# Decoder layer: the seven 256x256 projections from fp32 matmuls to three rounded-fp32 products of two-part operands

## The edit

Each weight matrix is loaded into a buffer that is used later for something else, and split once into two fp32r parts: ScalarE copies it with rounding (hi), VectorE subtracts (lo). The same is done with the operands made on the chip: the turned layer norms and the turned attention output are rounded by ScalarE from PSUM, and VectorE writes the rest; of the context, ScalarE rounds and GpSimd writes the rest. Each fp32 matmul becomes three fp32r matmuls of the same shape: hi x hi, hi x lo, lo x hi. To make room, the score buffers shrink from 8 and 8 tiles to 5 and 4, `xn2` shares its buffer with `xb` and `kf` with `ex`; the load of `xb` now waits for the turn of `xn2`, the load of the context only for its split. Nominal times in the list are set anew, and a step that waits for a bank now pushes later feed-forward steps back with it.

```diff
+    for n in range(7):
+        t = -11.5 + 0.7 * n if n < 3 else -5.5 + 1.4 * n
+        put(0, "split", n, scalar=t, vector=t + 1.68)
...
-            wq, wk, wv, wo = (sb(n, [P, C, D]) for n in ("wq", "wk", "wv", "wo"))
-            xwq, xwk, xwv = (sb(n, [P, C, D]) for n in ("xwq", "xwk", "xwv"))
+
+            wq, wk, wv, wo = (sb(n, [P, 2, C, D], F32R) for n in ("wq", "wk", "wv", "wo"))
+            xwq, xwk, xwv = (sb(n, [P, 2, C, D], F32R) for n in ("xwq", "xwk", "xwv"))
+            split = (wq, wk, wv, wo, xwq, xwk, xwv)
+            ctx_in = sb("ctx_in", [P, C, T])
...
-            xn1, xn2 = x_in, sb("xn2", [P, GB, D])
-            xn1T, xn2T, ctxs = (sb(n, [P, C, T]) for n in ("xn1T", "xn2T", "ctxs"))
+            xn1, xn2 = x_in, xb
+            xn1T, xn2T, ctxs = (sb(n, [P, 2, C, T], F32R) for n in ("xn1T", "xn2T", "ctxs"))
...
-            qf, kf = sb("qf", [P, C, T]), sb("kf", [P, C, T])
+            qf, kf = sb("qf", [P, C, T]), ex
...
-            NL, NX = 8, 8
+            NL, NX = 5, 4
...
-            oT = sb("oT", [P, C, S])
+            oT = sb("oT", [P, 2, C, S], F32R)
+            whole = [t.rearrange("p a b s -> p (a b s)")[:, n * C * D:(n + 1) * C * D].rearrange("p (c d) -> p c d", c=C)
+                     for t, n in ((att_x, 0), (att_x, 1), (att_x, 2), (att_x, 3), (xn3, 0), (xn3, 1), (x2, 0))]
...
-                for dst, src, n in ((wq, wqT, "wq"), (wk, wkT, "wk"), (wv, wvT, "wv")):
-                    eng.dma_start(dst[:, :, :], src.rearrange("(c p) o -> p c o", p=P)).then_inc(weights[n], 16)
...
                     elif step == "load_xb":
                         if g > 0:
-                            eng.wait_ge(x1_done, GB * g)
+                            eng.wait_ge(xn2_turned, g)
                             eng.dma_start(xb[:, :, :], x[GB * g:GB * g + GB].rearrange("b s d -> s b d")).then_inc(xb_loaded, 16)
                     elif step == "load_ctx":
-                        wait_count(eng, xk_psum, g)
-                        wait_count(eng, xv_psum, g)
-                        eng.dma_start(ctxs[:, :, :], ctxT.rearrange("(c p) t -> p c t", p=P)[:, :, T * g:T * g + T])\
+                        wait_count(eng, ctx_done, g)
+                        eng.dma_start(ctx_in[:, :, :], ctxT.rearrange("(c p) t -> p c t", p=P)[:, :, T * g:T * g + T])\
                            .then_inc(ctx_loaded, 16)
...
+                    elif step == "ctx":
+                        eng.wait_ge(ctx_hi, g + 1)
+                        eng.tensor_tensor(ctxs[:, 1, :, :], ctx_in[:, :, :], ctxs[:, 0, :, :].bitcast(F32), ALU.subtract)\
+                           .then_inc(ctx_done, 1)
...
-                        eng.activation(xn1T[:, :, :], halves(pbank(step, g)), ACT.Copy).then_inc(xn1T_done, 1)
+                        eng.activation(xn1T[:, 0, :, :], halves(pbank(step, g)), ACT.Copy).then_inc(xn1T_hi, 1)
+                    elif step == "split":
+                        eng.wait_ge(*((weights[("wq", "wk", "wv")[g]], 16) if g < 3 else (weights["late"], 16 * 6)))
+                        eng.activation(split[g][:, 0, :, :], whole[g], ACT.Copy).then_inc(split_hi, 1)
+                    elif step == "ctx":
+                        eng.wait_ge(ctx_loaded, 16 * g + 16)
+                        wait_count(eng, xk_psum, g)
+                        wait_count(eng, xv_psum, g)
+                        eng.activation(ctxs[:, 0, :, :], ctx_in[:, :, :], ACT.Copy).then_inc(ctx_hi, 1)
...
+                def rest(parts, whole):
+                    return eng.tensor_tensor(parts[:, 1, :, :], whole.rearrange("p (c t) -> p c t", c=C),
+                                             parts[:, 0, :, :].bitcast(F32), ALU.subtract)
...
+                        eng.wait_ge(split_hi, g + 1)
+                        eng.tensor_tensor(split[g][:, 1, :, :], whole[g], split[g][:, 0, :, :].bitcast(F32), ALU.subtract)\
+                           .then_inc(split_done, 1)
+                    elif step == "ln1T":
+                        eng.wait_ge(xn1T_hi, g + 1)
+                        rest(xn1T, pbank(step, g)[:, :]).then_inc(xn1T_done, 1)
+                    elif step == "ln2T":
+                        eng.wait_ge(xn2T_hi, g + 1)
+                        rest(xn2T, pbank(step, g)[:, :]).then_inc(xn2T_done, 1)
+                    elif step == "o_turn":
+                        eng.wait_ge(oT_hi, GB * g + n + 1)
+                        rest(oT, pbank(step, g, n)[:, 0:D]).then_inc(oT_done, 1)
...
+                PARTS = ((0, 0), (0, 1), (1, 0))
+
                 def project(step, g, w, src, done):
 
                     wait_pbank(eng, step, g)
                     for m in range(C):
                         for c in range(C):
-                            mm = eng.matmul(pbank(step, g)[:, m * T:(m + 1) * T], w[:, c, m * P:(m + 1) * P], src[:, c, :],
-                                            start=(c == 0), stop=(c == C - 1))
+                            for i, j in PARTS:
+                                mm = eng.matmul(pbank(step, g)[:, m * T:(m + 1) * T], w[:, i, c, m * P:(m + 1) * P], src[:, j, c, :],
+                                                start=(c + i + j == 0), stop=(c == C - 1 and i == 1))
                     mm.then_inc(done, 1)
 
                 def values(step, g, w, src, done):
@@ -793,8 +835,9 @@
                     wait_pbank(eng, step, g)
                     for b in range(GB):
                         for c in range(C):
-                            mm = eng.matmul(pbank(step, g)[:, b * D:(b + 1) * D], src[:, c, b * S:(b + 1) * S], w[:, c, :],
-                                            start=(c == 0), stop=(c == C - 1))
+                            for i, j in PARTS:
+                                mm = eng.matmul(pbank(step, g)[:, b * D:(b + 1) * D], src[:, i, c, b * S:(b + 1) * S], w[:, j, c, :],
+                                                start=(c + i + j == 0), stop=(c == C - 1 and i == 1))
                     mm.then_inc(done, 1)
...
-                            eng.wait_ge(weights["wq"], 16)
+                            eng.wait_ge(split_done, 1)
                         eng.wait_ge(xn1T_done, g + 1)
                         project(step, g, wq, xn1T, q_psum)
...
-                            mm = eng.matmul(pbank(step, g, n)[:, 0:D], oT[:, c, :], wo[:, c, :], start=(c == 0), stop=(c == C - 1))
+                            for i, j in PARTS:
+                                mm = eng.matmul(pbank(step, g, n)[:, 0:D], oT[:, i, c, :], wo[:, j, c, :],
+                                                start=(c + i + j == 0), stop=(c == C - 1 and i == 1))
```

More of the change, by code:

```diff
@@ L34, in decoder_layer_program @@
     QUARTER = TURN / 88
-    EARLY = ((0, 1.15), (28, 1), (66, 1.3), (110, 1.91))
+    EARLY = ((0.03, 1.15), (28, 1), (66, 1.3), (110, 1.89))
     STRETCH = 2.2
@@ L53, in steady @@
             put(at, step, g, n, stretch, **slots)
[L55 to L65, removed]
+        steady("load_x", sync=-22.31)
+        steady("ln1_stats", vector=-18.35, gpsimd=-17.15)
+        steady("ln1", vector=-12.82)
+        steady("ln1T", tensor=-9.57, scalar=-8.99, vector=-8.43)
+        steady("q", tensor=-7.63, scalar=-6.79, vector=-5.41)
+        steady("k", tensor=-5.28, scalar=-4.43, vector=-3.18)
+        steady("k_heads", vector=-2.97)
+        steady("v", tensor=-3.96, vector=-0.11)
+        steady("load_xb", sync=3.4)
+        steady("bias", gpsimd=7.2)
+        steady("load_ctx", sync=2.67)
+        steady("ctx", scalar=7.03, gpsimd=8.72)
         for b in range(GB):
-            steady("lin_scores", b, tensor=-0.73 + 4.6 * b)
+            steady("lin_scores", b, tensor=-0.86 + 4.6 * b)
         for n in range(NU):
-            u = 0.32 + 1.07 * n
-            steady("lin_copy", n, scalar=u + 0.02, gpsimd=u - 0.41)
+            u = 0.29 + 1.09 * n
+            steady("lin_copy", n, scalar=u + 0.16, gpsimd=u - 1.05)
         for b in range(GB):
@@ L73, in decoder_layer_program @@
                 if early:
-                    u = 3.37 + 5.4 * b + 2.64 * h
+                    u = 2.15 + 5.4 * b + 2.64 * h
                 else:
-                    u = 4.37 + 6.89 * b + 0.01 * h
+                    u = 4.18 + 7.01 * b + 0.02 * h
                 steady("lin_sums", 2 * b + h, tensor=u + 0)
[L78 to L87, removed]
+            steady("lin_out", b, scalar=u + 1.76)
+            u = 7.2 + 4.71 * b
+            steady("lin_turn", b, tensor=u - 0.36, vector=u + 0.67)
+            steady("o_turn", b, tensor=u + 0.87, scalar=u + 3.31, vector=u + 2.62)
+            steady("project", b, tensor=u + 4.06, vector=u + 4.76, gpsimd=u + 5.91)
+            steady("ln2", b, vector=u + 6.4)
+        steady("ln2T", tensor=18.18, scalar=19.21, vector=19.72)
+        steady("xq", tensor=21.97, scalar=22.28)
+        steady("xk", tensor=16.88, scalar=21.89)
+        steady("xv", tensor=12.39, scalar=20.27)
         for b in range(GB):
-            steady("max", b, tensor=23.14 + 2 * b)
```

(86 more changed lines are left out.)

## What the kernel has to compute

```python
x = x + attn(layernorm(x), Wq, bq, Wk, bk, Wv, bv, Wo, bo)     # phi(q) (cumsum of phi(k) v) / (phi(q) cumsum of phi(k)), then @ Wo.T + bo
x = x + xattn(layernorm(x), ctx, ctx, xWq, xWk, xWv)           # softmax(q k.T / 4) v, 16 heads of 16
x = x + ffn(layernorm(x))                                      # silu(t(x, w1)) * t(x, w2); gelu(t(h, h1)); gelu(t(h, h2)); t(h, w3)
# t(x, w) = (x @ w.T) * s with w in {-1, 0, 1}; widths 256 -> 1024 -> 1024 -> 1024 -> 256
# Wq, Wk, Wv, Wo, xWq, xWk, xWv are 256 x 256, fp32
```

## Where the time went without the edit

| | |
|---|---|
| time, median of 3 (range) | 1169.59 us (1168.13 to 1170.18) |
| the profiled execution's own time, its span | 1171.52 us, 1169.7 us |
| granted TensorE clock, mean | 0.988 |
| busy: PE, PEld, DVE, ACT, POOL | 1127.3, 907.8, 600.8, 593.3, 341.8 us |
| chain that ended last, by engine | PE 89%, DVE 4%, ACT 3%, issue 2%, POOL 1% |
| DMA | 148.56 MB, mean 127 GB/s |

### Profiler output for the unedited kernel

One profiled execution on the slowest core, in us unless ns is written; L12 is line 12 of the kernel. 1 busy time (PEld: TensorE's weight loads), 2 busy tenths in 40 slices (PEclk: granted clock), 3 DMA queues, 4 the chain that ended last, 5 costly groups with the idle time before them and its releaser, 6 DMA issues.

```text
span 1169.7 us, 24358 instructions
## 1 busy us (share of the span) xinstructions
PE 1127.3 (96%) x9666; PEld 907.8 (78%) x9666; DVE 600.8 (51%) x1381; ACT 593.3 (51%) x1014; POOL 341.8 (29%) x378
## 2 busy tenths in 40 slices
PE   4887999999999999999999999999999999999997
PEld 3666878787787878878788887878878787778886
DVE  2546753458435565545654565455754457534521
ACT  2345554635548364474546546364563836445532
POOL 3434250222604144041430515113250223400300
PEclk8889999999999999999999999999999999999999
DMA  3234554335323443234333263322542244333742
GB/s 113 64 116 130 181 172 153 101 120 177 115 81 115 139 150 124 94 109 163 111 126 113 81 194 108 128 91 95 181 137 81 96 152 155 109 116 114 251 150 73
DMA packets 62498, 148.56 MB, mean 127 GB/s; under 512 B 5936, under 2 KB 21424, under 8 KB 62384
## 3 DMA queue, kind: packets, MB, share of 16 engines
q1 hardware_dynamic: 58928, 135.44, 34.7%
q10 hardware_dynamic: 3456, 11.54, 3.1%
HBM read 130.17 MB, written 28.31 MB: 135 GB/s over the span
## 4 chain that ended last, share of the span: by engine, by line
PE 89%; DVE 4%; ACT 3%; issue 2%; POOL 1%; DMA 0%; SPq 0%; ACTq 0%; POOLq 0%; DVEq 0%
PE bank L956 37%; PE bank L941 10%; PE bank L787 9%; PE bank L839 8%; PE bank L971 5%; PE bank L796 5%; PE bank L812 5%; PE bank L897 3%; PE bank L779 2%; PE bank L821 2%; DVE xn L632 1%; PE bank L832 1%; PE bank L889 1%; ACT L614 1%; PE bank L914 1%
## 5 line engine op out<-in xcount | busy, mean ns | idle before, releaser
L492 POOL TENSOR_TENSOR att_l<-att_l,cst 128x512 f32<-128x512 f32 x128 | 167.0, 1321 | 338.1 <-ACT att_l L554 338.0
L956 PE MATMUL bank<-hidden_b,weight_ring 128*128 128x512 f32 x1024 | 264.7, 403 | 0.0
L956 PE MATMUL bank<-hidden_a,weight_ring 128*128 128x512 f32 x1024 | 264.0, 403 | 0.0
L956 PEld LDWEIGHTS bank<-hidden_a,weight_ring 128*128 128x128 f32 x1024 | 186.0, 188 | 40.7 <-issue 4.4
L956 PEld LDWEIGHTS bank<-hidden_b,weight_ring 128*128 128x128 f32 x1024 | 184.9, 188 | 41.3 <-issue 3.8
L614 ACT ACTIVATE hidden_full<-bank,columns_sb 128x512 f32<-128x512 f32 x128 | 88.2, 689 | 170.6 <-PE bank L956 170.0
L941 PE MATMUL bank<-hidden_b,weight_ring 128*128 128x512 f32 x512 | 140.4, 411 | 0.0
L503 POOL TENSOR_TENSOR hidden_a<-hidden_full,hidden_a 128x512 fp32r<-128x512 f32 x64 | 82.6, 1295 | 171.4 <-ACT hidden_a L609 171.4
L749 DVE TENSOR_TENSOR hidden_b<-hidden_full,hidden_b 128x512 fp32r<-128x512 f32 x64 | 45.2, 706 | 124.2 <-ACT hidden_b L620 124.2
L941 PEld LDWEIGHTS bank<-hidden_b,weight_ring 128*128 128x128 f32 x512 | 91.8, 188 | 18.6 <-DMA weight_ring<-weights_scratch 0.3
L554 ACT ACTIVATE att_l<-bank 128x512 f32<-128x512 f32 x128 | 72.9, 616 | 52.9 <-PE bank L839 52.9
(11 more groups left out here) (98 smaller groups left out, 1692.8 us busy)
## 6 DMA issues: line engine op xcount, KB each, us to landing
weight_ring<-weights_scratch SPq DMA_DIRECT2D x160, 512.0 KB, 3.3
weights_scratch<-in_h ACTq DMA_DIRECT2D x16, 512.0 KB, 4.6
xn3T_scratch<-hidden_b SPq DMA_DIRECT2D x16, 512.0 KB, 5.7
weight_ring<-weights_scratch SPq DMA_DIRECT2D x32, 256.0 KB, 2.6
weight_bits<-in_h SPq DMA_DIRECT2D x32, 256.0 KB, 3.8
x_in<-in_x SPq DMA_DIRECT2D x16, 256.0 KB, 3.9
xb<-in_x SPq DMA_DIRECT2D x16, 256.0 KB, 3.9
ctxs<-in_ctxT SPq DMA_DIRECT2D x16, 256.0 KB, 3.6
```

Of the source, the lines that this page charges most:

```text
L492: eng.tensor_tensor(slot, slot, causal.rearrange("p (o s) -> p o s", o=1).broadcast_to([P, 4, S]), ALU.mult)\
L956: mm = eng.matmul(pbank(step, g, n)[:, :], ring[:, slot, kk * P:(kk + 1) * P], src[:, part, kk, :], start=(kk == 0 and part == 0), stop=(k ...
```

## Measured

The edit saved 2.7% of the run time.

The changed kernel takes 1138.75 us (median of 4 runs, 1136.68 to 1139.79) against 1168.97 us for the kernel before in the same comparison: a ratio of 0.9729 (95% interval 0.9707 to 0.9752), about 31 us less. The profiled execution took 1139.79 us, with a span of 1137.9 us and a mean granted TensorE clock of 0.990.

A forecast was written before the change was run, and what follows sets the result against it. The prediction took TensorE as the bound, its projections' length deciding: about 15 us saved over 112 projections, less 3 us at the start, leaves 12, so 1158 us, range 1138 to 1182.

The forecast's parts named there:

- What bounds it: Whole kernel: TensorE bounds it, busy for 96% of the span and 89% of the chain that ended last.
- What an fp32 projection costs: Projections on TensorE: 8 fp32 records take 1.70 us, 2.65 with four feed-forward matmuls less 0.95 for those.
- What an fp32r matmul of 256 columns costs: New projection matmuls on TensorE: estimated at 0.131 us each, 24 ns of it fixed, so 1.57 us for a projection.
- the term of 15 us: Projections on TensorE: 0.13 us less for each of 112, about 15 us saved.
- The other reading: Projections on TensorE: 256 columns cost half of 512, 0.119 us a matmul, which would save 31 us.
- The start and the longer chains: Kernel start, without feed-forward matmuls as filler: layer norm rests, seven weight splits and late weights cost an estimated 3 us.
- The late weights: Kernel start: ScalarE, working in order, has to wait for late weights while 113 GB/s move; part of the 3 us.
- The weight load as the pace: Projections: 188 ns loads make a matmul 0.16 us, 25 us lost, about 1197 us; slower in all had 0.27.

## Review

### Why the prediction got the direction and missed the size

**The main cause.** The change makes the kernel about 31 us faster because three fp32r matmuls of 256 columns hold TensorE for less time than one fp32 matmul of them, and TensorE sets the time. Doubling the fp32 matmuls of the kernel before gave TensorE 190.2 us more work for 448 of them, 0.425 us each; a fourth product in the changed kernel gave it 51.2 us more for 448, 0.114 us each (the starts of such matmuls in the trace are 0.117 us apart). One matmul replaced saves 0.425 - 3 x 0.114 = 0.082 us, and 448 of them 36.6 us; TensorE's busy time fell by 37.1 us. Of that, 5.3 us came back as idle time. Nearly all of the gain, 30.6 us, lies behind the first feed-forward matmul, where the granted clock was 1.00 before and after.

**What bounds it: right.** The prediction took TensorE for the bound and its work for the time. With the new order, buffers and splits kept, but fp32 matmuls again, the kernel took 1172.9 us, as long as before (ratio 1.0016, 1.0002 to 1.0030); with fp32r matmuls alone put into the kernel before, each three times with the same operands and a constant tile in the place of the weights and the context, it took 1141.2 us, as little as the changed kernel. So TensorE's matmuls of the projections account for the gain, and the rest of the change is worth 2 us either way.

**What an fp32 projection costs: right.** It was read as 1.70 us, from the distance between the start of a projection and the end of the four feed-forward matmuls behind it, less what these cost in a long row. The doubled matmuls confirm it: 4 x 0.425 = 1.70. The eight records of one start 0.216 us apart, which gives 1.73.

**What an fp32r matmul of 256 columns costs: this step failed.** The kernel before had such matmuls only with 512 columns: sixteen in a row took 3.80 us, 0.2375 each, 24 ns more than the 213 ns in which 512 columns stream at 2.4 GHz. The prediction had two readings for 256 columns, 0.119 us if the cost goes by the columns, and 0.131 if the 24 ns are a fixed cost of each matmul, and it took the second without a row that decided between them. The measured 0.114 us (0.117 by the starts in the trace) is 7 to 10 ns above the 107 ns of streaming 256 columns: the 24 ns do not stand for each matmul. Not even each of the sixteen has them: the first two start 0.34 us apart, the fifteen from there on take 0.231 each, 18 ns above streaming, and the trace of the kernel before showed that already. So a projection takes 1.37 us, not 1.57, and the term of 15 us was really 37. The other reading, which the prediction named (31 us saved), was near in the matmul's price; that its 31 us are also the measured gain is luck, as that is 37 us less what came back as idle time. The forecast of 1158 us, 12 us less than before, was too cautious by 19; the measured 1138.75 us lies at the low end of its range.

The Trainium skill, in "TensorE: Matmul & The Clock Gate", section "Back-to-back issue gap", gives for the isolated distance of two matmuls at the full clock their columns divided by 2.4 GHz and 2.5 ns more; an estimate by that rule is 109 ns for 256 columns and 216 for 512. The matmuls here are not isolated, as each has a weight load of its own: their 114 to 117 ns and 231 ns lie 5 to 8 and 15 ns above it, and the measurement decides. In "FP8 and Floating Point Precision", section "TensorE Precision Notes", it says that a true fp32 matmul makes four passes through the array; the doubled matmuls agree, with 425 ns each against 4 x 107 = 427.

**The start and the longer chains: near in the sum, not in the way told.** The prediction put 3 us there, for roundings, rests and weight splits at the start, where no feed-forward matmuls fill the gaps, and for ScalarE held up by late weights. In the measured times the rest of the change, with fp32 matmuls, costs 2.0 us. In the traces it costs more at the start and gives some back later. With fp32 matmuls the first feed-forward matmul starts at 121.6 us with the rest of the change and at 117.0 us without it, and what follows is 2.8 us shorter; with fp32r matmuls it starts at 115.7 us with the rest and at 107.8 us without it, and what follows is 7.8 us shorter; the attention work ahead of it is the same. So TensorE's saving shortens the start too (121.6 to 115.7 us with the rest of the change in both), but in the changed kernel the new work takes nearly all of that back: its start is 1.2 us shorter than before. The late weights were not the reason: ScalarE waited for a weight once, for 0.9 us. TensorE's waits for a turned operand went from 2.4 to 5.2 us in total, since VectorE's rest now comes behind ScalarE's copy, and a wait of 3.8 us for GpSimd's masked scores is new. Each start is that of one traced execution, at a granted clock from 0.88 (before) to 0.95 (fp32r matmuls alone), so these microseconds are rough. A part of the new idle time comes with the shorter matmuls themselves: with those alone, without any split, TensorE's idle time rose from 42.4 to 48.2 us.

**The weight load as the pace: did not come about.** The strongest way to a slower kernel was that a load with a mean of 188 ns sets the distance of the matmuls. The mean of a group of them is still 189 ns in the changed kernel, and its matmuls, each with a load of its own, follow each other after 117 ns. Here the length of a load's record did not tell how often one could start.

**What stays open.** Why 512 columns cost 18 ns and 256 columns 7 to 10 ns above their streaming time was not tried, nor why the first two records of that row lie further apart. What gives back behind the start what the new work costs at it was not found. With fp32 matmuls the new order and buffers are 2 us slower than the old, with fp32r matmuls 2 us faster (1138.75 against 1141.2 us, intervals overlapping); how splits, order and buffers share in that was not separated, and the fp32r matmuls alone ran at a mean granted clock of 0.992 to 0.993, the changed kernel at 0.988 to 0.990.

### What to carry to other kernels

When a matmul is exchanged for several of another kind, look for its price in a pair of groups that begins and ends with the same kinds of neighbours: the distance between starts alone puts a part of one group on the next. In a long row leave out the first distance, which here was 0.34 us against 0.231. Where two readings of an unmeasured shape are left, as a fixed cost or one by columns, the forecast should stand between them, or its range be centred on both. Where TensorE has work in every gap, time that it saves is time saved: behind the first feed-forward matmul 31.4 us less work made the kernel 30.6 us shorter, also at the price of much more work on the other engines (46 us on VectorE, 24 on GpSimd and 12 on ScalarE, which with the fp32 matmuls kept made the kernel 2 us slower). Where it waits for them, at the start, 5.7 us less work bought 1.2.

### What the runs showed of the hardware

- A 256-column fp32 matmul held TensorE for 0.425 us, a 256-column fp32r matmul for 0.114 us, by the busy time that 448 more of them added, at a mean granted clock of 0.99 (2.4 GHz is 1): a ratio of 3.7, so three products paid and a fourth did not. With four products the kernel took 1.4% longer than the kernel before (1188.4 against 1170.9 us): 4 x 0.1143 = 0.457 us exceed 0.425.
- Fifteen 512-column fp32r matmuls in a row took 3.46 us, 0.231 each, in both kernels: about twice the 0.114 to 0.117 us of half the columns.
- Weight loads whose records had a mean of 189 ns in one group stood between matmuls that start 117 ns apart: the loads' records overlap.
- Executions of the kernel before took from 1167.6 us, at a mean granted clock of 0.993, to 1174.2 us, at 0.986; in the traced one the clock was 0.88 up to the first feed-forward matmul and 1.00 behind it.
